# An attention kernel with a second context bank, its small scaling moved to GpSimd and its query splitting moved to VectorE

**Profile.** One profiled execution on the slowest core, in us unless ns is written; L12 is line 12 of the kernel. 1 busy time (PEld: TensorE's weight loads), 2 busy tenths in 40 slices (PEclk: granted clock), 3 DMA queues, 4 the chain that ended last, 5 costly groups with the idle time before them and its releaser, 6 DMA issues.

```text
span 390.1 us, 5798 instructions; the slowest of 8 cores (377.4 to 390.1 us)
## 1 busy us (share of the span) xinstructions
PE 312.9 (80%) x2140; PEld 257.5 (66%) x2140; DVE 256.0 (66%) x461; ACT 215.6 (55%) x332; POOL 170.7 (44%) x152
## 2 busy tenths in 40 slices
PE   7999999968677596967769679696975949579877
PEld 7878888846455475856558557575763738468776
DVE  4579887755999855739497494765839485661332
ACT  2566334248787836648296484845648374561223
POOL 2666737565686637271634725528263000001203
PEclk9999999978999877869699896887969688799989
DMA  6997000000796919485577965939476494956001
GB/s 184 317 308 251 0 16 0 3 1 0 128 186 118 200 23 175 93 160 108 108 143 123 169 122 94 179 63 191 74 141 128 89 163 61 207 96 125 1 2 54
DMA packets 137532, 44.88 MB, mean 115 GB/s; under 512 B 133600, under 2 KB 136416, under 8 KB 136864
## 3 DMA queue, kind: packets, MB, share of 16 engines
q1 hardware_dynamic: 137216, 44.38, 56.9%
q10 hardware_dynamic: 288, 0.14, 0.1%
HBM read 10.43 MB, written 0.52 MB: 28 GB/s over the span
## 4 chain that ended last, share of the span: by engine, by line
PE 58%; DVE 24%; DMA 7%; ACT 4%; issue 3%; POOL 3%; SPq 0%; DVEq 0%; POOLq 0%; ACTq 0%
PE pair L1414 14%; PE s_pair L1397 12%; DVE split L1274 11%; DVE low_max L1259 7%; PE pre_bank L1397 7%; PE pair L542 4%; PE bank L1431 3%; PE pre_bank L542 3%; PE pair L1373 3%; DMA pT_odd<-split 3%; DMA pT_even<-split 2%; PE bank L557 2%; PE pre_bank L633 2%; ACT split L1036 2%; DMA gu_raw<-in_gu 2%
## 5 line engine op out<-in xcount | busy, mean ns | idle before, releaser
L1274 DVE SCALAR_TENSOR_TENSOR split<-prob,rec,split 128x1024 f16<-128x1024 f32 x64 | 89.3, 1396 | 1.0 <-ACT split L1036 0.8
L1259 DVE TENSOR_REDUCE low_max<-s_pair 128x1 f32<-128x1024 f32 x32 | 39.1, 1222 | 73.1 <-PE s_pair L1397 72.8
L1028 ACT ACTIVATE prob<-s_pair,low_max 128x1024 f32<-128x1024 f32 x32 | 35.6, 1113 | 80.6 <-DVE low_max L1259 80.6
L1036 ACT ACTIVATE split<-prob,rec 128x1024 f16<-128x1024 f32 x64 | 73.0, 1142 | 7.1 <-DMA pT_odd<-split 3.6
L793 POOL TENSOR_TENSOR q_lo<-q_sb,q_hi 128x512 fp32r<-128x512 f32 x15 | 29.9, 1994 | 81.8 <-ACT q_hi L1003 81.8
L1414 PE MATMUL pair<-pT_odd,v_lo 128*64 128x256 f16 x128 | 22.1, 330 | 27.5 <-DVE cT_lo L1280 27.5
L1259 DVE TENSOR_REDUCE low_max<-pre_bank 128x1 f32<-128x1024 f32 x32 | 39.0, 1217 | 6.0 <-PE pre_bank L1397 5.2
L1028 ACT ACTIVATE prob<-pre_bank,low_max 128x1024 f32<-128x1024 f32 x32 | 35.7, 1115 | 8.2 <-DVE low_max L1259 8.0
L1414 PE MATMUL pair<-pT_even,v_lo 128*64 128x256 f16 x128 | 21.5, 322 | 23.1 <-DVE cT_lo L1280 23.1
L664 POOL TENSOR_TENSOR h_lo<-hid,h_hi 128x256 fp32r<-128x256 f32 x10 | 7.3, 733 | 70.0 <-ACT h_hi L657 70.0
L929 POOL TENSOR_TENSOR rotated<-q_sb,qcs 32x512 f32<-32x512 f32 x26 | 36.4, 1400 | 2.0
(11 more groups left out here) (221 smaller groups left out, 854.8 us busy)
## 6 DMA issues: line engine op xcount, KB each, us to landing
qn_raw<-in_qn SPq DMA_DIRECT2D x2, 1024.0 KB, 15.0
ow_raw<-in_ow SPq DMA_DIRECT2D x1, 2048.0 KB, 20.3
kvu<-in_kvu SPq DMA_DIRECT2D x1, 1024.0 KB, 11.2
qp_raw<-in_qp SPq DMA_DIRECT2D x1, 1024.0 KB, 20.1
dn_raw<-in_dn SPq DMA_DIRECT2D x1, 768.0 KB, 14.6
x<-in_x SPq DMA_DIRECT2D x2, 256.0 KB, 3.4
gu_raw<-in_gu SPq DMA_DIRECT2D x2, 256.0 KB, 6.5
gu_raw<-in_gu SPq DMA_DIRECT2D x1, 512.0 KB, 7.5
```

The source lines that it names most:

```text
L1028: nc.scalar.activation(prob[i % PROB_BUFS][:, :], S_PAIR[i % 2], ACT.Exp, bias=low_max[n % 2][:, b:b + 1], accum_out=total[n % 2][:, b:b + ...
L1036: nc.scalar.activation(split[i % SPLIT_BUFS][:, 0, :], prob[i % PROB_BUFS][:, :], ACT.Copy, scale=rec[n % 2][:, b:b + 1]).then_inc(at.phi, 1)
L1259: nc.vector.reduce_max(low_max[n % 2][:, b:b + 1], S_PAIR[i % 2], AX, negate=True).then_inc(at.mx, 1)
L1274: nc.vector.scalar_tensor_tensor(split[i % SPLIT_BUFS][:, 1, :], prob[i % PROB_BUFS][:, :], rec[n % 2][:, b:b + 1], split[i % SPLIT_BUFS][ ...
```

**Old kernel.**

| what | value |
|---|---|
| median of 3 runs (lowest, highest) | 392.9 us (391.02, 394.44) |
| time of the profiled execution | 391.94 us |
| its slowest core: span, mean granted TensorE clock | 390.1 us, 0.886 |
| spans of the 8 cores | 377.4 to 390.1 us |
| TensorE matmul busy | 312.9 us, 80% |
| VectorE busy | 256.0 us, 66% |
| ScalarE busy | 215.6 us, 55% |
| GpSimd busy | 170.7 us, 44% |

**Reference program.**

```
x = x + 0.5 * ffn(layernorm(x));  x = x + attn(layernorm(x));  x = x + 0.5 * ffn(layernorm(x))
ffn(x)  = ((silu(x gate_w^T * gate_s) * (x up_w^T * up_s)) down_w^T) * down_s
attn: q = x q_w^T                         16 heads of 128 + 64 (rotary part)
      kv_lat, k_pe = x kv_down_w^T        64 + 64;  kv_ln = layernorm(kv_lat) * ln_g + ln_b
      k_nope, v = kv_ln kv_up_w^T         per head 128 + 128;  rotary applied to q_pe and k_pe
      probs = softmax([q_nope, q_pe] [k_nope, k_pe]^T / sqrt(192));  out = (probs v) out_w^T
```

**Change tried.** The context of even groups is summed in bank 6, that of odd groups in bank 3, and `context(n, 0)` waits for the read-out of the group before the last one instead of the last one. `context_high` and `context_low` move from block 1 to block 0. GpSimd computes `lowered` (as a multiply of two 128x1 tiles, with a constant tile `lower`) in every block, and VectorE's `reciprocal` waits for it. The raw queries alternate between `q_sb` and one slot of `xn` (`raw_queries`). GpSimd's four turning operations are issued one per block behind `lowered`, starting in block 1 of the group, instead of in one run; `queries_out` moves from block 0 to block 2. `low_queries` of groups 3 to 15 moves from GpSimd to VectorE, to block 3. The banks of the second feed-forward part are renamed so that they keep clear of bank 6, with the waits that follow from it. The list of TensorE keeps its order.

The diff, without the lines that only raise the count of ready constants from 2 to 3:

```diff
@@ -58,7 +58,8 @@
 NORMS = [0, 2, 4, 6] + [0, 2, 6, 4] + [0, 2]
 KEYS, LAST = 4, 8
 PROB_BUFS, SPLIT_BUFS, TURNED_BUFS = 3, 4, 2
-Q_BUFS, LEAD_Q = 3, 3
+Q_BUFS, LEAD_Q, TURNS = 3, 3, 4
+assert TURNS == HG
 LAG_V = 2
 SECOND_NORM = NG - LEAD_Q
 GU = 2 * INTER
@@ -247,14 +248,14 @@
         bank += [top.enter_context(nc.psum_tensor(f"bank{i}", [P, 512], F32))[:, :] for i in (6, 7)]
         T_BANK, G_BANK, U_BANK, D_BANK = bank[0:2], bank[2:4], bank[4:6], bank[6:8]
         S_PAIR = [pre_bank, s_pair]
-        QP_BANK, O_BANK, Y_BANK = bank[2], bank[3], bank[7]
+        QP_BANK, O_BANK, Y_BANK = bank[2], [bank[6], bank[3]], bank[7]
         FOLD_BANK, TURN_BANK, WO_BANK = bank[6:8], bank[0:2], bank[7]
 
-        GU2_BANK = [bank[6], bank[4], bank[5], bank[0]]
+        GU2_BANK = bank[4:6] + bank[0:2]
         D2_BANK = [[bank[2][:, 0:HID], bank[2][:, HID:2 * HID]], [bank[3][:, 0:HID], bank[7][:, 0:HID]]]
 
         def norm_bank(m):
-            return T_BANK[m % 2] if m < LAST else [bank[2], bank[1]][m - LAST]
+            return T_BANK[m % 2] if m < LAST else [bank[2], bank[6]][m - LAST]
 
         def query_bank(n):
             return bank[0] if n < 2 else QP_BANK
@@ -270,6 +271,7 @@
         ident = sbuf(top, "ident", [P, P])
         cs = sbuf(top, "cs", [P, CT, 2, HALF])
         step = sbuf(top, "step", [P, 1])
+        lower = sbuf(top, "lower", [P, 1])
         exp_ready = sbuf(top, "exp_ready", [P, 1])
         scales = sbuf(top, "scales", [P, 2, MT])
         gs, us = scales[:, 0, :], scales[:, 1, :]
@@ -621,8 +623,8 @@
         def second_up(pe, e, j):
             if j == 0:
                 pe.wait_ge(ln.lo, LAST + e + 1)
-            if e == 0 and 1 <= j < 4:
-                pe.wait_ge(at.e, HG * NG - 1 if j < 3 else HG * NG)
+            if e == 0 and j < 4:
+                pe.wait_ge(at.e, HG * NG - 1 if j < 2 else HG * NG)
             reach(pe, f2.sg, MT * e + j - 3)
             reach(pe, f2.hf, MT * e + j - 3)
             sides = ((gate_col(j), 0), (up_col(j), HC)) if j < FULL else ((up_col(j), 0),)
@@ -787,10 +789,14 @@
                                     ALU.subtract).then_inc(kv.v_lo, 1)
 
 
+        def raw_queries(n):
+
+            return xn[:, 1, :, :] if n >= LEAD_Q and n % 2 else q_sb
+
         def low_queries(eng, vec, n):
 
             eng.wait_ge(at.qhi, n + 1)
-            vec.tensor_tensor(q_lo[n % Q_BUFS][:, :, :], q_sb[:, :, :], f32(q_hi[n % Q_BUFS][:, :, :]), ALU.subtract
+            vec.tensor_tensor(q_lo[n % Q_BUFS][:, :, :], raw_queries(n)[:, :, :], f32(q_hi[n % Q_BUFS][:, :, :]), ALU.subtract
                               ).then_inc(at.qlo, 1)
 
 
@@ -845,11 +851,12 @@
                 nc.gpsimd.memset(ident[:, :], 0.0).then_inc(pr.zero, 1)
                 nc.gpsimd.memset(eps[:, :], EPS).then_inc(pr.consts, 1)
                 nc.gpsimd.memset(mhalf[:, :], -0.5).then_inc(pr.consts, 1)
+                nc.gpsimd.memset(lower[:, :], 1.0 / RAISE).then_inc(pr.consts, 1)
                 pool.wait_ge(pr.zero, 1)
                 nc.gpsimd.affine_select(out=ident[:, :], in_=ident[:, :], compare_op=ALU.not_equal, fill=1.0,
                                         base=0, pattern=[[-1, P]], channel_multiplier=1).then_inc(pr.ident, 1)
                 nc.gpsimd.memset(k_tok[:, :, ONE:LAT], 1.0).then_inc(pr.ones, 1)
-                pool.wait_ge(pr.consts, 2)
+                pool.wait_ge(pr.consts, 3)
                 norm_root(pool, 0)
                 norm_root(pool, 1)
 
@@ -911,36 +918,52 @@
                 low_queries(pool, nc.gpsimd, 2)
 
                 turned_q = xn[:, 0, :, :]
-
-                def turn_queries(n):
-
-                    if n == LEAD_Q:
-                        pool.wait_ge(pr.wo_hi, N_FOLD)
-                        pool.wait_ge(pr.wo_lo, N_FOLD)
-                    pool.wait_ge(at.qlat, n + 1)
-                    pool.wait_ge(ld.qcs, 16)
-                    middle = LAT + HALF
-                    for i, (out, to, here, table) in enumerate(((turned_q, slice(LAT, P), slice(LAT, P), 0),
-                                                                (rotated, slice(LAT, middle), slice(middle, P), 1),
-                                                                (rotated, slice(middle, P), slice(LAT, middle), 1))):
-                        rows_ = here.stop - here.start
-                        if i:
-                            pool.wait_ge(at.turn, 3 * (n - LEAD_Q) + i)
-                        nc.gpsimd.tensor_tensor(out[to, :, :], q_sb[here, :, :],
-                                                qcs[here, n // PAIRS, table, :].unsqueeze(1).to_broadcast([rows_, 2, HC]),
-                                                ALU.mult).then_inc(at.turn, 1)
-                    pool.wait_ge(at.turn, 3 * (n - LEAD_Q + 1))
-                    nc.gpsimd.tensor_tensor(q_sb[LAT:P, :, :], turned_q[LAT:P, :, :], rotated[LAT:P, :, :], ALU.add
-                                            ).then_inc(at.qtok, 1)
-                    pool.wait_ge(at.qtok, n + 1)
+                middle = LAT + HALF
+                products_of = ((turned_q, slice(LAT, P), slice(LAT, P), 0), (rotated, slice(LAT, middle), slice(middle, P), 1),
+                               (rotated, slice(middle, P), slice(LAT, middle), 1))
+
+                def turn_queries(n, k):
+
+                    done = TURNS * (n - LEAD_Q) + k
+                    if k == 0:
+                        pool.wait_ge(at.qlat, n + 1)
+                        if n == LEAD_Q:
+                            pool.wait_ge(ld.qcs, 16)
+                            pool.wait_ge(pr.wo_hi, N_FOLD)
+                            pool.wait_ge(pr.wo_lo, N_FOLD)
+                    pool.wait_ge(at.lowered, done + 2)
+                    raw = raw_queries(n)
+                    if k < TURNS - 1:
+                        out, to, here, table = products_of[k]
+                        nc.gpsimd.tensor_tensor(out[to, :, :], raw[here, :, :],
+                                                qcs[here, n // PAIRS, table, :].unsqueeze(1
+                                                    ).to_broadcast([here.stop - here.start, 2, HC]), ALU.mult
+                                                ).then_inc(at.turn, 1)
+                    else:
+                        nc.gpsimd.tensor_tensor(raw[LAT:P, :, :], turned_q[LAT:P, :, :], rotated[LAT:P, :, :], ALU.add
+                                                ).then_inc(at.turn, 1)
+                    pool.wait_ge(at.turn, done + 1)
+
+                def lower_total(n, b):
+
+                    i = block(n, b)
+                    pool.wait_ge(at.e, i + 1)
+                    nc.gpsimd.tensor_tensor(lowered[n % 2][:, b:b + 1], total[n % 2][:, b:b + 1], lower[:, :], ALU.mult
+                                            ).then_inc(at.lowered, 1)
 
                 output_weights_low(pool, 3)
+                pool.wait_ge(pr.wo_lo, N_FOLD)
                 for n in range(NG):
-                    if n + LEAD_Q < NG:
-                        turn_queries(n + LEAD_Q)
-                        low_queries(pool, nc.gpsimd, n + LEAD_Q)
-                    if n == SECOND_NORM:
-                        norm_root(pool, LAST)
+                    for b in range(HG):
+                        lower_total(n, b)
+                        if n or b:
+                            g, k = divmod(block(n, b) - 1, TURNS)
+                            if g + LEAD_Q < NG:
+                                turn_queries(g + LEAD_Q, k)
+                        if (n, b) == (SECOND_NORM, 2):
+                            pool.wait_ge(at.lowered, block(n, b) + 1)
+                            norm_root(pool, LAST)
+                            pool.wait_ge(ln.rstd, LAST + 1)
                 for e in range(2):
                     for j in range(MT):
                         second_hidden_low(pool, e, j)
@@ -991,16 +1014,21 @@
                 def latent_queries(n):
 
                     act.wait_ge(at.qp, n + 1)
-                    reach(act, at.qlo, n)
+                    reach(act, at.qlo, n if n < LEAD_Q else n - 1)
+                    if n == LEAD_Q:
+                        act.wait_ge(pr.wo_lo, N_FOLD)
                     rows_ = slice(0, LAT if n < LEAD_Q else P)
-                    nc.scalar.activation(q_sb[rows_, :, :], query_bank(n)[rows_, :].rearrange("p (h q) -> p h q", h=2), ACT.Copy
+                    nc.scalar.activation(raw_queries(n)[rows_, :, :], query_bank(n)[rows_, :].rearrange("p (h q) -> p h q", h=2), ACT.Copy
                                          ).then_inc(at.qlat, 1)
 
                 def queries_out(n):
-                    act.wait_ge(at.qtok, n + 1)
+                    if n < LEAD_Q:
+                        act.wait_ge(at.qtok, n + 1)
+                    else:
+                        act.wait_ge(at.turn, TURNS * (n - LEAD_Q + 1))
                     act.wait_ge(at.qlat, n + 1)
                     reach(act, at.s, HG * (n - Q_BUFS + 1))
```

(22 more changed lines are left out.)

4 lines of the change are left out of this document (2 added, 2 removed).

**Outcome.** Faster: a run takes 14.0% less time than it did.

The changed kernel takes 337.2 us, the median of 4 runs (336.9 to 338.01), against 392.1 us of the kernel before beside it: a ratio of 0.860, with a 95% interval of 0.855 to 0.864. The forecast was 335 us. In some executions of a kernel one half of the cores runs at a lower granted clock and the time is longer; the ratios leave these executions out, the medians do not. The profiled execution took 338.01 us; its cores span 328.5, 328.5, 336.2, 327.9, 328.0, 327.9, 327.2 and 330.4 us. One core, core 2, is 5.8 us or more behind the rest, and it sets the time. In each of the other three executions too the slowest core takes some 335 us and the fastest 328.

The account below looks back on a forecast made before the run. TensorE's wait for the single context bank, and VectorE's behind it, were taken to bound attention. 390.1 - 71.0 - 11.5 + 8.8 + 15.3 + 2 = 333.7 us of span, 335 us in all; own range 317 to 350, with the clock case 317 to 354.

Parts of the forecast that it names:

- the wait: Attention groups 3 to 15: VectorE's 71.0 us wait for scores goes with two context banks; VectorE becomes the bound; -71.0 us.
- the coupling: Attention stage: a few short waits between engines, 0 to 0.5 us in each of 13 groups; +2 us.
- `lowered` off VectorE: All 64 blocks: VectorE loses a 128x1 multiply of 0.18 us to GpSimd, with over 1.2 us to spare; -11.5 us.
- `low_queries` on VectorE: 13 groups: one 128x512 subtraction of 0.68 us moves from GpSimd to VectorE; +8.8 us, bounds 0 and +25 us.
- slower remainders: 52 GpSimd turns each delay a VectorE remainder by 0.45 us, 23.4 us, less 8.1 us of present collisions; +15.3 us.
- So the bank, not the DMA, ends this wait: TensorE's context wait: the only bank frees after cT_hi and cT_lo are read, while the transposes were done long before.
- The wait is thus paid twice: TensorE in attention: each wait costs a stop and then slow matmuls at the 1.2 GHz level behind it.
- Start ... left alone: Start, second FFN and last store: only a memset and three waits on old events, below 0.3 us.
- A clock that stays low: Rival: short TensorE waits keep matmuls partly at 1.2 GHz and TensorE is the bound; 351 us, chance 0.08.
- Whole hits: Rival: every GpSimd turn blocks a VectorE remainder for its full length, 42 us more; 377 us, chance 0.09.
- GpSimd as a link of the block: Rival: the sum queues behind a turn waiting for a remainder, 2.0 us in 52 blocks; 439 us, chance 0.03.
- The change did remove the wait: Answers the rival that context would wait as long for something else; 392 us, chance 0.02.

Follow-up runs that it names:

- e9: Kernel before with the second context bank and the read-out in block 0, nothing else of the change: ratio 0.876.
- e1: Kernel before, still one context bank, with the context read-out moved from block 1 to block 0: ratio 0.897.
- e2: Kernel before with the second context bank alone, read-out still in block 1: 349.4 us, ratio 0.899.
- e3: Kernel before with 28 small filler transposes a group ahead of the waiting half of context: 371.6 us, ratio 0.954.
- e10: Changed kernel with the second half of context(n-3) ahead of scores(n, 0) in TensorE's list: 332.0 us, ratio 0.849.
- e6: Changed kernel with GpSimd's four turning operations 8 columns wide instead of 256, so the output differs: 325.2 us, ratio 0.825.
- e12: Changed kernel with second half of x loaded earlier, turns one block later and second context half ahead of scores(n, 0): 318.9 us, ratio 0.815.

**Why the prediction was right, and where it was not.**

The time came out within 0.7% of the forecast, and the likeliest case is the one that came. But its sum holds a step that failed and several terms that were mis-sized and offset each other. The experiments split it in two. The bank and the early read-out were to give 71 us; alone they gave 51 (e9). The moves between VectorE and GpSimd were to cost 11.5 less than 8.8 + 15.3, which is 12.6 us; against e9 they gave 8.4. Each half is 20 us off, one way and the other. That they cancel is luck, and so is most of the closeness of the total.

For the slowest core, in us:

| term | predicted | measured |
|---|---|---|
| VectorE idle in the stage: the wait, and the coupling | -71.0, +2 | -70.5 |
| `lowered` off VectorE | -11.5 | -8.9 busy |
| `low_queries` on VectorE | +8.8 | +8.9 |
| slower remainders | +15.3 | +8.2 |
| rest: smaller operations, and overlaps counted once | 0 | -3.4 |
| the stage | -56.4 | -65.7 |
| start | 0 | +7.5 |
| end | 0 | +4.3 |
| span | -56.4 | -53.9 |

**The wait goes, whole (right in size).** VectorE's idle time in the stage, which is the stretch less its busy time, was 253.94 - 176.20 = 77.7 us and is 188.24 - 180.99 = 7.3, of which 5.0 is the new wait of the reciprocal. VectorE became the bound at full clock of TensorE, as the forecast had it.

**"So the bank, not the DMA, ends this wait" (the step that failed).** The DMA was rightly excluded, but what ended the wait was as much the place where the bank was read out. The prediction names this place in its first part (cT_lo is reached at 203.91 behind a maximum and a remainder), and then gives the whole 71 us to the bank and "nothing" to the move. e1 takes 43 of 59.5 us with one bank. e2 shows the other half of the error: `output(n-3)` "still waits for `cT_lo` of n-3, now read earlier; nothing" is true only because of that move; without it 22.4 us of wait arise just there. The total was right since the change has both edits.

**"The wait is thus paid twice" (right).** e3 shows it: 17.6 us of the stage by the clock alone.

**`lowered` (mis-sized: -11.5 counted, about -1.7 worth).** Its busy time went, but 5.0 us of waits for GpSimd and 4.7 us of slower remainders came. The bound of 0.1 us a block for the new wait held on average (5.0 / 64 = 0.08), though one wait was 1.8 us. The reasoning "GpSimd has over 1.2 us" looked at a free GpSimd. It did not follow what the late sum does behind a turn that a remainder blocks, beyond the rival in which this happens in all 52 blocks. It happens about once in a group.

**Collisions (mis-sized: +15.3 predicted, +8.2 measured).** The 0.45 us for each of 52 turns was worked out for turns that begin beside a maximum. In the trace 12 turns end in a whole hit of 1.05 us, 5 in about 0.3, 22 in 0.1 and the rest in nothing: 12.6 + 1.5 + 2.2 = 16.3 us, less the 8.1 of before. The blocked sum shifts the phase, and the phase decides. The 8.1 us were the wrong thing to start from: they are what collisions cost while VectorE mostly waits. With the wait gone and nothing moved they cost 64 x (1.660 - 1.27) = 25 us (e9), so the spreading and the moves took collisions away instead of adding them. The Trainium skill ("SBUF — State Buffer", section "Who interferes with whom") has it that the operation that comes second is blocked for the whole length of the first; the trace agrees, with a product of 2.38 us behind a remainder of 1.26 and, three microseconds later, a remainder of 2.32 us behind a product of 1.27, while the maxima keep their 1.21 us.

**"Start ... left alone" and the end (a step that missed: below 0.3 us predicted, +11.8 measured).** At the start no term stood for a core on which `uvb` falls behind `wq_lo`, which is not an effect of the change: the kernel before has such a core too, hidden by the spread of its stage. At the end the transposes have a part in it, as e10 shows by half of the loss; the other half is open. The prediction had checked them against a group (9.69 in 12.7 us) and not against the last two, where the read-out must wait for the newest of them.

**The upper end of the range (a sum that does not come out).** It is given as 350 us, with 4.5 for the coupling and half of what the query subtraction and the collisions could add. By the bounds stated above it, these could add 25 - 8.8 = 16 and 57.4 - 15.3 = 42 us, half of which is 29: 368 us. The time lies well inside either.

**What would show it:** of the marks named ahead, these came: no `context` wait on `cT_lo`, clock 1.00, VectorE at 96%, TensorE at 90%, remainders at 1.525 us, reciprocals waiting 0.08 us on average. Groups take 11.38 to 12.60 us, a little below the 12 to 13 named. Groups 13 and 14, named near 11, take 11.61 and 11.62 us (for group 15 the stage ends inside it). Their remainders are back at 1.26 to 1.28 us, since no turns are left, but VectorE is busy 11.46 and 11.45 us of each: the second layer norm stands there (its statistics take about 1 us and its scaling `xn` 0.73 in group 13, `xT_lo` 0.68 in group 14), which the forecast of near 11 left out.

**The rivals.** A clock that stays low didn't come: it is 1.00 in the stage, although TensorE still has 24 short waits for the exponential there, 17.9 us in all and none above 1.9. Whole hits came, for about one turn in four (12 of 52). GpSimd as a link of the block came as rarely: 12 of 64 sums take about 1 us instead of 0.19. The change did remove the wait.

**Open:** the worth of the spreading alone, what holds the 2.5 us that the end of e10 still has over the kernel before, and what sets the order of `uvb` and `wq_lo` on the cores whose load is not late. The parts overlap, so they don't add up: e1's 43 and e2's 44 give 51.

**What to carry to other kernels.**

Where a wait stands on a buffer, look first at where the read-out of that buffer stands in its engine's list: here an earlier place gave as much as a second buffer, and a second buffer alone moved the wait to the next reader. A wait that goes does not give its whole length: here 17 of 71 us came back as collisions that were not there while the engine stood idle. Work moved between VectorE and GpSimd takes its collisions along: 11.5 us taken off the busier engine were worth 1.7, while the same GpSimd work shifted by one block was worth about 8. After a large gain read start, stage and end of every core again: which core is last, and why, will have changed.

**What was not expected of the hardware.**

- A 128x1 product on GpSimd takes 0.19 us alone, and 1.05 us when it falls behind a remainder; its mean in the stage is 0.43 us. A tiny operation can be the most delayed one.
- Four transposes of a group take 9.66 to 10.63 us in a row in the rows above. At 11.2 us a group the DMA share is 1.03, and the two kernels with the shortest stage, e6 and e12, end at the same 177 to 179 us, though VectorE is busy for 93% of it in one and 98% in the other. Whether the transposes or TensorE set that floor wasn't separated.
- A load of 512 KB lands after 20.5 to 24.2 us on the 8 cores in one execution, and after 15.6 to 17.0 when it is issued ahead of three other loads.
- Which of two operations on VectorE and GpSimd comes first, by some tenths of a microsecond at 37 us, goes with the start of attention: the 101 of 112 cores with `uvb` first start at 86.2 to 90.7 us, and the 11 with `wq_lo` first at 90.6 to 96.8. The slowest of eight is what the metric sees.
- In the 21 us that hold TensorE's stop of 4.98 us the granted clock is 0.84, a mean over its two levels of 1.2 and 2.4 GHz (matmuls of 128x256 take 0.28 us ahead of the stop and 0.41 behind it); 17.9 us of stops in the stage, none above 1.9 us, leave it at 1.00.
